# The leading chunks of an RWKV time mix keep their state by weighted sums, in a reordered chunk

## The edit

- In the leading chunks a half's four scans are replaced. A table `fade` holds the powers of the decay for each row of a chunk, written once by one scan per block of channels. The clipped exponentials are multiplied in place by `fade`, and the same instruction sums them into `gained`; a second such instruction multiplies by `v` and sums again. The carried state is multiplied by the decay of a whole chunk and the sums are added to it.
- The exponentials of the two halves of a leading chunk have a buffer each; `r` has two PSUM banks instead of one, and the channel mix's receptance four instead of two.
- TensorE computes `k` of two blocks, then `v` of the two, in every chunk, with the next chunk's transposes in between. ScalarE and VectorE have a new order: the second half's recurrence of a leading chunk comes behind the mixing of the next chunk and its first low parts.
- The recurrence of the own chunks loses its branches for leading chunks, and keeps its instructions.

```diff
     yA_lo, at = fixed("tm_yA_lo", [P, KT, NO], F32R, at)
 
+
+    fade, fade_end = fixed("tm_fade", [P, KT, CH], F32, ab0)
+    assert fade_end <= ab0 + (8 * NO + 16) * 4
...
 
     pK = [bank(2), bank(3)]
     pV = ps[:, 4:6, :]
-    pR = bank(6)
+    pR = [bank(6), bank(7)]
     pOut = [bank(i) for i in (7, 0, 1, 2, 3)]
     cm_halo = bank(4)
     cm_pT = [bank(i) for i in (5, 0, 1, 7)]
     cm_pK = [bank(4), bank(3)]
-    cm_pR = [bank(5), bank(7)]
+    cm_pR = [bank(i) for i in (5, 7, 0, 1)]
     cm_acc = [bank(i) for i in (0, 1, 2, 7)]
     ctx_banks = [[bank(6), bank(2)], [bank(5), bank(6)]]
     pMean = bank(6)
...
     def ek_pair(c, h):
 
         n, o = N[c], 2 * h * N[c] if c >= PRE else 0
-        return ek[:, o:o + 2 * n].rearrange("p (m n) -> p m n", m=2)
+        home = ekv if c < PRE and h else ek
+        return home[:, o:o + 2 * n].rearrange("p (m n) -> p m n", m=2)
 
     def ekv_pair(c):
         return ekv[:, 0:2 * N[c]].rearrange("p (m n) -> p m n", m=2)
...
             pool.wait_ge(ident_done, 2)
             g.tensor_copy(identb[:, :], ident[:, :]).then_inc(ident_done, 1)
 
+            g.memset(pulse[:, 0:1], 1.0).then_inc(pulse_done, 1)
+            g.memset(pulse[:, 1:CH], 0.0).then_inc(pulse_done, 1)
             pool.wait_ge(rate_done, 1)
             g.tensor_scalar(ew[:, :], ew[:, :], CLIP, None, ALU.min).then_inc(clip_done, 1)
...
                 act.wait_ge(k_done, KT * c + m + 1)
-                if m % 2 == 0 and c + h:
-
-                    act.wait_ge(wkv, wkv_before(c, h) if c < PRE else wkv_before(PRE, 0) if c == PRE else
+                if m % 2 == 0 and c:
+
+                    act.wait_ge(wkv, wkv_before(c - 1, h) + WKV_PRE if c < PRE else wkv_before(PRE, 0) if c == PRE else
                                 wkv_before(c - 1, h) + WKV_OWN)
                 s.activation(ek_pair(c, h)[:, m % 2, :], pK[m % 2][:, 0:n], ACT.Exp).then_inc(ek_done, 1)
                 if c >= PRE:
...
             def tm_receptance(c, m):
                 if c >= PRE:
                     act.wait_ge(r_done, KT * (c - PRE) + m + 1)
-                    s.activation(er[m // 2][:, m % 2, 0:N[c]], pR[:, 0:N[c]], ACT.Exp,
+                    s.activation(er[m // 2][:, m % 2, 0:N[c]], pR[m % 2][:, 0:N[c]], ACT.Exp,
                                  scale=-1.0).then_inc(er_done, 1)
 
             def magnitudes(i):
...
             tm_normalise(1)
             weights = iter([R, O, KEY0])
             mags = iter(range(MAGS_TM))
-            for c in range(CHUNKS - 1):
-                nxt, then, own = c + 1, c + 2, c >= PRE
+            for c in range(PRE):
+                if c:
+                    tm_highs(c, 1)
                 tm_exponentials(c, 0)
-                tm_receptance(c, 0)
-                if c == 0:
-                    tm_exponentials(c, 1)
-                tm_transposed(nxt)
-                if c:
-                    tm_exponentials(c, 1)
-                tm_receptance(c, 1)
-                tm_parts(nxt)
-                if c == 0:
-                    tm_exponentials(c, 2)
-                if not own:
-                    weight_high(next(weights))
-                if c and not own:
-                    magnitudes(next(mags))
-                if then < CHUNKS:
-                    tm_normalise(then)
-                if c:
-                    tm_exponentials(c, 2)
-                tm_receptance(c, 2)
-                tm_highs(nxt, 0)
+                tm_exponentials(c, 1)
+                tm_transposed(c + 1)
+                tm_parts(c + 1)
+                tm_normalise(c + 2)
+                tm_exponentials(c, 2)
+                weight_high(next(weights))
                 tm_exponentials(c, 3)
-                tm_highs(nxt, 1)
-                tm_receptance(c, 3)
-                if nxt >= PRE:
-                    tm_highs(nxt, 2)
-                if c == 0:
-                    magnitudes(next(mags))
-
-            c = CHUNKS - 1
+                tm_highs(c + 1, 0)
+                magnitudes(next(mags))
+
+            c = PRE
+            tm_highs(c, 1)
+            tm_highs(c, 2)
             tm_exponentials(c, 0)
             tm_exponentials(c, 1)
-            magnitudes(next(mags))
+            tm_transposed(c + 1)
+            tm_parts(c + 1)
             tm_receptance(c, 0)
             tm_receptance(c, 1)
+            tm_exponentials(c, 2)
+            tm_exponentials(c, 3)
+            tm_highs(c + 1, 0)
+            tm_receptance(c, 2)
+            tm_receptance(c, 3)
+
+            c = PRE + 1
+            tm_highs(c, 1)
+            tm_highs(c, 2)
+            tm_exponentials(c, 0)
+            tm_exponentials(c, 1)
+            tm_receptance(c, 0)
+            tm_receptance(c, 1)
+            magnitudes(next(mags))
             tm_y_high(c - 1, 0)
+            tm_exponentials(c, 2)
+            tm_exponentials(c, 3)
+            tm_receptance(c, 2)
+            tm_receptance(c, 3)
             magnitudes(next(mags))
-            tm_exponentials(c, 2)
-            tm_receptance(c, 2)
+            tm_y_high(c - 1, 1)
             magnitudes(next(mags))
-            tm_exponentials(c, 3)
-            tm_receptance(c, 3)
-            tm_y_high(c - 1, 1)
             tm_y_high(c, 0)
             tm_y_high(c, 1)
             weight_high(REC)
...
+            def tm_fade(m):
+
+                dve.wait_ge(ew_done, 1)
+                dve.wait_ge(pulse_done, 2)
+                decay = ew[:, m:m + 1].broadcast_to([P, CH])
+                v.tensor_tensor_scan(fade[:, m, ::-1], decay, pulse[:, :], 0.0, ALU.mult,
+                                     ALU.add).then_inc(fade_done, 1)
+
+            def tm_chunk_decay(h):
+                dve.wait_ge(fade_done, 2 * h + 2)
+                ms = slice(2 * h, 2 * h + 2)
+                v.tensor_tensor(ew_chunk[:, ms], fade[:, ms, 0], ew[:, ms], ALU.mult).then_inc(decay_done, 1)
+
+            def tm_state(c, h):
+
+                n = N[c]
+                g = KT * c + 2 * h + 2
+                ms = slice(2 * h, 2 * h + 2)
+                e = ek_pair(c, h)
+                assert steps.k == wkv_before(c, h) and n == CH
+                steps.settle()
+                dve.wait_ge(ek_done, g)
+                dve.wait_ge(decay_done, h + 1)
+                steps.mark(v.tensor_scalar(e, e, E_CLIP, E_UNCLIP, ALU.min, ALU.max))
+
+                steps.mark(v.scalar_tensor_tensor(out=faded[:, ms, :], in0=carry[:, ms, :], scalar=real[:, c + 1:c + 2],
+                                                  in1=ew_chunk[:, ms].unsqueeze(2).broadcast_to([P, 2, 2]),
+                                                  op0=ALU.mult, op1=ALU.mult))
+                steps.settle(1)
+                steps.mark(v.tensor_scalar(e[:, :, 0:HALO], e[:, :, 0:HALO], real[:, c:c + 1], None, ALU.mult))
+                steps.settle()
+                for m in range(2):
+                    steps.mark(v.scalar_tensor_tensor(out=e[:, m, :], in0=e[:, m, :], scalar=1.0,
+                                                      in1=fade[:, 2 * h + m, :], op0=ALU.mult, op1=ALU.mult,
+                                                      accum_out=gained[:, 2 * h + m, 1:2]))
+                dve.wait_ge(v_done, g)
+                for m in range(2):
+                    steps.settle(1)
+                    steps.mark(v.scalar_tensor_tensor(out=e[:, m, :], in0=e[:, m, :], scalar=1.0,
+                                                      in1=pV[:, m, 0:n], op0=ALU.mult, op1=ALU.mult,
+                                                      accum_out=gained[:, 2 * h + m, 0:1]))
+                steps.settle()
+                steps.mark(v.scalar_tensor_tensor(out=carry[:, ms, :], in0=gained[:, ms, :], scalar=real[:, c + 1:c + 2],
+                                                  in1=faded[:, ms, :], op0=ALU.mult, op1=ALU.add))
+
             def tm_recurrence(c, h):
 
-                n, own = N[c], c >= PRE
+                if c < PRE:
+                    tm_state(c, h)
+                    return
+                n = N[c]
                 g = KT * c + 2 * h + 2
                 ms = slice(2 * h, 2 * h + 2)
                 state, e, values = ab_of(c), ek_pair(c, h), ekv_pair(c)
                 pairs = 2 * (c - PRE) + h
                 assert steps.k == wkv_before(c, h)
                 steps.settle()
-                if own:
-
-                    wait(dve, num_done, pairs)
-                    steps.mark(v.tensor_copy(state[:, :, :, 0], carry[:, ms, :]))
+                wait(dve, num_done, pairs)
+                steps.mark(v.tensor_copy(state[:, :, :, 0], carry[:, ms, :]))
                 dve.wait_ge(ek_done, g)
                 steps.mark(v.tensor_scalar(e, e, E_CLIP, E_UNCLIP, ALU.min, ALU.max))
...
             tm_statistics(0)
+            tm_fade(0)
             dve.wait_ge(setup, 2)
...
             dve.wait_ge(real_in, 16)
-            dve.wait_ge(ew_done, 1)
             weights = iter([R, O, KEY0])
-            for c in range(CHUNKS):
```

(121 more changed lines are left out.)

## What the kernel has to compute

```python
def step(carry, kv):                       # over the 2048 rows of a sequence
    a, b = carry
    kt, vt = kv
    ekt = jnp.exp(jnp.clip(u + kt, -20.0, 20.0))
    out = (a + ekt * vt) / (b + ekt + 1e-08)
    ek = jnp.exp(jnp.clip(kt, -20.0, 20.0))
    return ((ew * a + ek * vt, ew * b + ek), out)
...
k = xk @ W_key
v = xv @ W_value
r = jax.nn.sigmoid(xr @ W_recept)
w = -jnp.exp(time_decay)
u = time_first
wkv = wkv_scan(k.astype(jnp.float32), v.astype(jnp.float32), w, u).astype(x.dtype)
x = x + r * wkv @ W_out
```

## Where the time went without the edit

| what | value |
|---|---|
| time, median of 2 runs | 474.27 us (473.43 to 475.11) |
| the profiled execution: its time, its span on core 3 | 472.87 us, 470.8 us |
| span of the 8 cores | 463.9 to 470.8 us |
| busy over the span: PE, DVE, ACT | 392.0 (83%), 357.7 (76%), 258.3 us (55%) |
| the chain that ended last | DVE 34%, PE 21%, ACT 15%, DMA 13%, issue 11% |

### One profiled run, no edit

How to read it: one execution, slowest core, us unless ns; L and a number is a source line. 1 busy time by engine, 2 the same in 40 slices (tenths; PEclk the granted TensorE clock), 3 DMA queues, 4 the chain that set the end, 5 groups by cost and what they waited for, 6 DMA issues and landing times.

```text
span 470.8 us, 5432 instructions; the slowest of 8 cores (463.9 to 470.8 us)
## 1 busy us (share of the span) xinstructions
PE 392.0 (83%) x1910; PEld 304.2 (65%) x1910; DVE 357.7 (76%) x560; ACT 258.3 (55%) x491; POOL 135.0 (29%) x152
## 2 busy tenths in 40 slices
PE   0599589599797978866999999996996769999996
PEld 0468468387796956745788787855875658854542
DVE  3778899899999999599257446586778994558673
ACT  1969746667383604754524526326229986447551
POOL 2050209032011436670000000008138681452110
PEclk9999799889898989799799999995999998999999
DMA  7962008031042360415045687750464423500001
GB/s 194 257 174 69 1 10 231 0 144 35 3 178 89 95 219 1 149 52 148 32 117 170 201 270 230 223 172 2 178 180 119 149 90 92 178 0 0 24 24 45
DMA packets 26730, 53.51 MB, mean 114 GB/s; under 512 B 1232, under 2 KB 1616, under 8 KB 26704
## 3 DMA queue, kind: packets, MB, share of 16 engines
q1 hardware_dynamic: 26704, 53.18, 36.6%
HBM read 52.12 MB, written 1.05 MB: 113 GB/s over the span
## 4 chain that ended last, share of the span: by engine, by line
DVE 34%; PE 21%; ACT 15%; DMA 13%; issue 11%; POOL 5%; SPq 1%; POOLq 0%; DVEq 0%; ACTq 0%
DVE tm_ab L1154 5%; DMA raw<-in_w_down 4%; PE ps L1842 3%; PE ps L1895 3%; DMA raw<-in_w_value 3%; DVE w_lo L1094 3%; DVE tm_x_lo L1111 3%; DMA raw<-in_w_gate 2%; DVE raw L1361 2%; ACT w_hi L725 2%; ACT xa_E L964 2%; PE ps L1760 2%; ACT tm_xi L735 2%; PE ps L1584 2%; DVE tm_ekv L1146 2%
## 5 line engine op out<-in xcount | busy, mean ns | idle before, releaser
L1579 PE MATMUL ps<-tm_x_hi,w_hi 128*128 128x512 f32 (+2 forms) x192 | 67.7, 367 | 23.8 <-DVE tm_ekv L1146 11.7
L1580 PE MATMUL ps<-tm_x_hi,w_lo 128*128 128x512 f32 (+2 forms) x192 | 66.0, 358 | 0.0
L1579 PEld LDWEIGHTS ps<-tm_x_hi,w_hi 128*128 128x128 f32 x192 | 39.1, 204 | 33.2 <-DVE tm_ekv L1146 13.6
L1094 DVE TENSOR_TENSOR w_lo<-raw,w_hi 128x2048 fp32r<-128x2048 f32 x17 | 40.0, 2354 | 21.6 <-ACT w_hi L725 21.6
L1584 PE MATMUL ps<-tm_x_lo,w_hi 128*128 128x512 f32 (+2 forms) x192 | 47.2, 369 | 1.2 <-DVE tm_x_lo L1111 1.1
L725 ACT ACTIVATE w_hi<-raw 128x2048 fp32r<-128x2048 f32 x17 | 32.5, 1916 | 22.8 <-DMA raw<-in_w_value 13.9
L1580 PEld LDWEIGHTS ps<-tm_x_hi,w_lo 128*128 128x128 f32 x192 | 39.1, 204 | 4.1
L1584 PEld LDWEIGHTS ps<-tm_x_lo,w_hi 128*128 128x128 f32 x192 | 34.7, 208 | 7.6 <-DVE tm_x_lo L1111 2.3
L649 POOL TENSOR_TENSOR ln_sc<-ln_mv,eps 128x1 f32<-128x1 f32 (+1 forms) x6 | 2.1, 350 | 113.1 <-DVE ln_mv L1340 113.1
L806 ACT ACTIVATE raw<-raw 128x2048 f32<-128x2048 f32 x12 | 23.0, 1914 | 17.9 <-DMA raw<-in_w_down 13.1
L1713 PE MATMUL ps<-cm_x_hi,w_hi 128*128 128x512 f32 x64 | 25.7, 401 | 5.0 <-DVE cm_rl L1286 3.6
(11 more groups left out here) (232 smaller groups left out, 1079.1 us busy)
## 6 DMA issues: line engine op xcount, KB each, us to landing
raw<-in_w_gate SPq DMA_DIRECT2D x8, 1024.0 KB, 6.2
raw<-in_w_up SPq DMA_DIRECT2D x8, 1024.0 KB, 5.6
raw<-in_w_down SPq DMA_DIRECT2D x8, 1024.0 KB, 6.6
raw<-in_w_key SPq DMA_DIRECT2D x5, 1024.0 KB, 6.7
raw<-in_w_value SPq DMA_DIRECT2D x5, 1024.0 KB, 8.4
tm_xi<-in_x SPq DMA_DIRECT2D x2, 1024.0 KB, 13.0
raw<-in_w_recept SPq DMA_DIRECT2D x2, 1024.0 KB, 6.7
raw<-in_w_q SPq DMA_DIRECT2D x2, 1024.0 KB, 5.7
```

Source lines behind the costliest of these rows:

```text
L1094: v.tensor_tensor(w_lo[n % RING][:, :, :], raw[i % RAW][:, :, :], w_hi[n % RING][:, :, :].bitcast(F32), ALU.subtract).then_inc(lo_done, 1)
L1579: mm(out[:, 0:N[c]], w_hi[i][:, k, cols], xh[k], start=k == 0, stop=False)
L1580: mm(out[:, 0:N[c]], w_lo[i][:, k, cols], xh[k], start=False, stop=False)
```

## Measured

Change in run time: -3.1%.

The changed kernel takes 460.0 us (median of 11 runs, 458.84 to 463.58) against 476.13 us of the kernel before on the same chip: ratio 0.9687, with a 95% interval of 0.9654 to 0.9721. The profiled execution took 458.04 us.

A forecast was written before the change was run, and what follows sets the result against it. The prediction took VectorE to bound the kernel where the change acts: 17 us off six halves less 3.8 for the table shortens its queue by 13, so 474.3 - 13 - 1 = 460.3 us, range 454 to 467.

The forecast's parts named there:

- What bounds the leading chunks: Leading chunks: VectorE bounds them, busy 83.83 of 89 us, so its queue getting 13 us shorter shortens the time.
- the order and buffers together: Leading chunks: second buffer of the exponentials and earlier work on the next chunk may save 1 to 2 us of idle time.
- low parts behind a recurrence: Leading chunks, slower case: new order makes TensorE wait for them, some 3 us; with scan-speed products, 478 us in all.
- The size of the sums: Leading chunks, VectorE: a half falls from 7.2 to 4.4 us, products at 0.70 each; six halves give back 17 us.
- the table: VectorE: writing it costs four scans; the first falls into idle time, the other three cost 3.8 us.
- The feared speed of a scan: Leading chunks, slower case: products with a sum take 1.3 us each, so six halves give back only 3 us.
- TensorE's room: Leading chunks: TensorE needs 72 us for three, against 76 for VectorE, so it takes back little of the saving.
- The start: Start of the kernel: the table's first scan falls into VectorE's idle time, so it costs nothing.
- The own chunks: Own chunks: instructions kept and VectorE still full (53.89 of 55 us busy), so no gain is given.
- What follows moves ahead unchanged: After the own chunks: later stages shift earlier without changing, apart from a few tenths from the receptance's banks.
- The receptance's banks: Behind the own chunks: the receptance's banks give a few tenths of a us.

## Review

### Why the prediction was right in its time and wrong in its main reason

The time was forecast as 460.3 us and measured as 460.0 us; against the kernel before that is a ratio of 0.970 forecast and 0.969 measured. That the two lie so close is luck. The forecast took 14 us off the leading chunks and nothing elsewhere. The runs show 18.6 us off the leading chunks, 8.5 lost at the start and ahead of the channel mix, and 4.4 won in the channel mix. The main reason that the forecast gave did not hold.

**What bounds the leading chunks.** The prediction said that VectorE bounds them, from its 83.83 busy us of 89, so that whatever leaves its queue leaves the time. That step failed. With the weighted sums alone, in the old order, the leading stretch took 95.8 us, against 94.7 before, while VectorE's busy time on one core fell from 87.72 of 95.5 us to 70.25 of 96.2. A loop between the engines held the chunk at some 31 us: the first value projection of a chunk waits until the last recurrence of the chunk before has read PSUM, and TensorE's order puts the next transposes and six projections behind it, on which the next recurrence depends. The scans ran behind the read and so filled time that would otherwise have been idle. A busy share near one told that VectorE had little to spare. It did not tell that VectorE set the pace.

**The main cause of the gain** is that the new order opens this loop, so that the shorter work on VectorE counts. None of the loop's three waits (1.7 to 2.7, 2.8 to 4.1 and 4.2 to 4.8 us in the kernel before, over the cores) is left in the changed kernel. The leading stretch took 94.7 us before, 95.8 with the sums alone, 89.3 with the new order and buffers alone, and 76.1 with both. The largest piece tried is TensorE's order, two key projections and the transposes ahead of the values (these two weren't told apart): moved alone, beside the sums, it brought the stretch from 95.8 to 86.2 us; with the old order put back in two chunks of the changed kernel, the stretch grew by 11 us (76.1 to 87.2), and the time was 471.6 and 472.8 us, against 472.6 to 475.5 of the kernel before on that chip. The prediction gave the order and buffers together 1 to 2 us of idle time; alone they are worth 5.4 us, and without them the sums are worth nothing. With the scans kept, TensorE waits in the new order for low parts behind a recurrence (2.89, 1.31 and 3.86 us on one core), as the forecast feared; in the leading chunks of the changed kernel no such wait is over 0.5 us.

**The size of the sums.** A half of a leading chunk was put at 4.4 us and took 3.7, since products follow each other after 0.61 us, not 0.70, and the small ones overlap. Six halves give back 21 us of VectorE's queue, not 17. With the table against it the queue got 17 us shorter, not 13: its busy time in the leading stretch fell from 87.8 to 70.4 us in the old order and from 84.7 to 67.8 in the new one. Of that the old order gave nothing to the time, and the new one 13.2 us, which is near the 13 forecast only because a larger saving was used in part. The feared speed of a scan (1.3 us) didn't appear. The Trainium skill, in "DVE: opcode table, instruction layouts, handler registers and perf-mode slots", section "Datapath and trigger behaviour", says that the built-in scan runs at half throughput; the rows agree, with 1.2 us for a scan of 512 elements and 0.61 us for a product.

**TensorE's room.** The prediction held that TensorE needs 72 us for the three chunks and takes little back. It was busy for 69.15 of 74.8 us, so this held; VectorE is busy for 67.5 us in the same stretch, and both are now close to full. Part of TensorE's room came from its clock. With the sums alone, behind a wait of 3.86 us, TensorE was granted 0.50, the 1.2 GHz level, and matmuls followed each other after 0.43 us instead of 0.23; over the leading stretch the granted clock rose from 0.91 before to 0.97 after, in the median over the cores. Not every such wait did this: in the changed kernel the clock stayed at 1.00 behind 3.67 us of idle time on core 4 and was 0.50 behind 3.65 us on core 0. The Trainium skill, "TensorE: Matmul & The Clock Gate", section "Wait — 56ns, not 53.3ns?", gives 426.7 ns from start to start for this width at the lower clock, which these rows bear out.

**The start.** The first scan of the table was said to fall into idle time. The first clip came at 38.9 us instead of 37.2 (38.6 with the sums alone, 36.7 with the order alone). Of this, 0.8 us is an operation of GpSimd that took 1.02 us beside this scan instead of 0.20, and on which the normalising waits; the rest has no cause shown.

**The own chunks** were given nothing, and took 51.0 us against 50.6. Right.

**What follows moves ahead unchanged.** That step failed too. From the first residual addition to the channel mix 33.0 us pass instead of 26.2, as TensorE waits for the context's key weights. Their load stands in the queue behind loads that wait for ScalarE's magnitudes, which the new order puts behind the receptances: it moved ahead by 9.3 us, TensorE's need of it by 18.6 (core 4). With this load put ahead of two others the stage took 25.6 us, and cores 4 to 7 ended some 8 us earlier.

**The receptance's banks** were given a few tenths, which is too little. The channel mix became 4.4 us shorter (98.6 to 94.2). Before, TensorE waits there once for ScalarE to read a receptance bank:

```profile
PE ps L1760 <- ACT cm_gate L935: 2.8, 1, 2.8
```

That is core 4; it is 2.7 to 4.7 us over the eight cores. The wait is there in both kernels that keep two banks (the sums alone, and the sums with TensorE's keys first; 98.5 and 99.2 us) and on no core of those with four (93.1 to 95.2 us). It accounts for most of the 4.4 us; the four banks alone weren't tried.

The ledger, in medians over the cores: +1.7 at the start, -18.6 in the leading chunks, +0.5 in the own ones, +6.8 and -4.4 behind them, +0.4 in the rest of the block. That makes -13.6 us; the median span fell by 13.7, from 467.9 to 454.2 us.

It stays open how the 10 us between the one move on TensorE (86.2 us) and the full change (76.1 us) divide between ScalarE's order, VectorE's order and the second buffer of exponentials.

### What to carry to other kernels

When a busy engine sits in a pipeline with fixed orders, follow one round of the loop before pricing what is taken off it: which wait recurs on each engine, what released it, and whether the work to be removed stands before or behind that release. Work behind the release is free until the loop is opened, and opening the loop is worth little until that work is gone; try such parts together. And when a stretch gets shorter, look at the loads that the next stage needs: a transfer queued behind another engine's work doesn't move ahead with the rest.

### What the runs showed of the hardware that was not expected

A scan on VectorE held GpSimd back. The first operation of GpSimd on the scales of chunk 0 takes 0.20 us where VectorE is idle (kernel before and the new order with scans), and 1.02 us where the table's first scan runs beside it, ending with the scan, as in the kernel after (core 4, GpSimd and VectorE):

```profile
10.49 1.02 POOL L562 TENSOR_SCALAR sc<-mv 128x4 f32<-128x4 f32 x1 [7.46 <-DVE mv L1099]
```

```profile
10.33 1.19 DVE L1131 TENSOR_TENSOR_SCAN tm_fade<-ew,tm_pulse 128x512 f32<-128x512 f32 x1
```

That is 0.8 of the 1.7 us lost at the start. The Trainium skill, "Perfetto Trace Analysis", section "Optimizing Scalar/DVE Operations", states that GpSimd and VectorE share an SBUF read port; these rows fit that.
